# Normalise in two halves, weight loads before w2a, final product on two engines

### What is the reference?

```python
xn = _layernorm(x, axis=-1)
s = _L0_attn_ref(xn, ...)            # 16 heads, causal, [2048, 1024] per core
g = _silu(_L0_ffn_ref(xn, ...))      # DEPTH = 2 layers:
#   x = x + local_attention(...) @ wo
#   h = layernorm(shift_token(x)) * lg + lb
#   a, g = split(h @ w1 + b1, 2)     # w1: 1024 x 5460, HID = 2730
#   x = x + (a * gelu(g)) @ w2 + b2  # w2: 2730 x 1024
x = x + s * g
```

### What was edited?

Three edits. In the first stage the normalisation of a tile is two instructions of 512 columns in place of one of 1024, and a transpose waits only for the half that it reads. In each MLP half the loads of groups 0 and 1 of `w1` are issued ahead of `w2a` in place of behind it; the buffers and the sizes of the loads stay. In the last stage the products of odd chunks go to VectorE, those of even chunks stay on GpSimd.

```diff
--- before.py
+++ after.py
@@ -397,11 +397,16 @@
         if _lvl < 2:
             last_tile_tr[par] = t_nmr
             continue
-        t_xn = p.v(lambda e, xs=xs, sc=sc: e.tensor_scalar(out=xs, in0=xs,
-                                                           scalar1=stat[:, sc + 6:sc + 7],
-                                                           scalar2=stat[:, sc + 7:sc + 8],
-                                                           op0=ALU.mult, op1=ALU.add),
-                   waits=[t_nmr])
+        t_xn_h = []
+        for hf2 in range(2):
+            t_xn_h.append(p.v(lambda e, xs=xs, sc=sc, hf2=hf2: e.tensor_scalar(
+                out=xs[:, hf2 * 512:(hf2 + 1) * 512],
+                in0=xs[:, hf2 * 512:(hf2 + 1) * 512],
+                scalar1=stat[:, sc + 6:sc + 7],
+                scalar2=stat[:, sc + 7:sc + 8],
+                op0=ALU.mult, op1=ALU.add),
+                waits=[t_nmr]))
+        t_xn = t_xn_h[-1]
         if _lvl < 3:
             last_tile_tr[par] = t_xn
             continue
@@ -412,7 +417,7 @@
             b = bank_of(P1, bk * 512)
             t_tr = p.t(lambda e, xs=xs, c=c, pt=pt: e.transpose(
                 pt, xs[:, c * 128:(c + 1) * 128], id_f32[:, :]),
-                waits=[t_xn, tok_idf] + pw_waits([b]) +
+                waits=[t_xn_h[c // 4], tok_idf] + pw_waits([b]) +
                       (tok_guards if tt == 0 and c == 0 else []))
             pw_done([b], t_tr)
             tr_last = t_tr
@@ -1590,13 +1595,25 @@
 
             mid = ar.alloc(f"mid{l}_{hh}", [128, NHC * 1024], BF16)
             w2a_sb = ar.alloc(f"w2a_{l}{hh}", [128, 11 * 1024], BF16)
+            w1a = [ar.alloc(f"w1a{l}{hh}{jj}", [128, 8 * 512], BF16) for jj in range(2)]
+            w1g = [ar.alloc(f"w1g{l}{hh}{jj}", [128, 8 * 512], BF16) for jj in range(2)]
+            w1_rd = [None, None]
+            pre_w1 = {}
+            for gi2 in (0, 1):
+                g0b, gwb = (0, 128) if gi2 == 0 else (128, 128)
+                ta2 = p.gdma(lambda e, g0b=g0b, gwb=gwb, gi2=gi2, w1a=w1a: e.dma_start(
+                    out=vap(w1a[gi2], 0, [(gwb, 8), (1, gwb)]),
+                    in_=W["w1"][l, :, g0b:g0b + gwb].rearrange("(c p) m -> p c m", p=128)),
+                    chain=f"w1a{gi2}")
+                tg2 = p.gdma(lambda e, g0b=g0b, gwb=gwb, gi2=gi2, w1g=w1g: e.dma_start(
+                    out=vap(w1g[gi2], 0, [(gwb, 8), (1, gwb)]),
+                    in_=W["w1"][l, :, HID + g0b: HID + g0b + gwb].rearrange("(c p) m -> p c m", p=128)),
+                    chain=f"w1g{gi2}")
+                pre_w1[gi2] = (ta2, tg2)
             p.gdma(lambda e, w2a_sb=w2a_sb: e.dma_start(
                 out=vap(w2a_sb, 0, [(1024, 11), (1, 1024)]),
                 in_=W["w2"][l, 0:1408, :].rearrange("(c p) m -> p c m", p=128)),
                 chain="w2")
-            w1a = [ar.alloc(f"w1a{l}{hh}{jj}", [128, 8 * 512], BF16) for jj in range(2)]
-            w1g = [ar.alloc(f"w1g{l}{hh}{jj}", [128, 8 * 512], BF16) for jj in range(2)]
-            w1_rd = [None, None]
             glu_scr = ar.alloc(f"glu{l}{hh}", [128, 512], BF16, side="right")
             asc_scr = ar.alloc(f"asc{l}{hh}", [128, 2 * 512], BF16, side="right")
             asc_free = [None, None]
@@ -1608,14 +1625,19 @@
             prev_glu = None
             for gi, (g0, gw) in enumerate(groups):
                 jj = gi % 2
-                tok_wa = p.gdma(lambda e, g0=g0, gw=gw, jj=jj, w1a=w1a: e.dma_start(
+                if gi in pre_w1:
+                    tok_wa, tok_wg = pre_w1[gi]
+                else:
+                    tok_wa = None
+                tok_wa = tok_wa or p.gdma(lambda e, g0=g0, gw=gw, jj=jj, w1a=w1a: e.dma_start(
                     out=vap(w1a[jj], 0, [(gw, 8), (1, gw)]),
                     in_=W["w1"][l, :, g0:g0 + gw].rearrange("(c p) m -> p c m", p=128)),
                     waits=[w1_rd[jj]], chain=f"w1a{jj}")
-                tok_wg = p.gdma(lambda e, g0=g0, gw=gw, jj=jj, w1g=w1g: e.dma_start(
-                    out=vap(w1g[jj], 0, [(gw, 8), (1, gw)]),
-                    in_=W["w1"][l, :, HID + g0: HID + g0 + gw].rearrange("(c p) m -> p c m", p=128)),
-                    waits=[w1_rd[jj]], chain=f"w1g{jj}")
+                if gi not in pre_w1:
+                    tok_wg = p.gdma(lambda e, g0=g0, gw=gw, jj=jj, w1g=w1g: e.dma_start(
+                        out=vap(w1g[jj], 0, [(gw, 8), (1, gw)]),
+                        in_=W["w1"][l, :, HID + g0: HID + g0 + gw].rearrange("(c p) m -> p c m", p=128)),
+                        waits=[w1_rd[jj]], chain=f"w1g{jj}")
                 mw = []
                 off = 0
                 while off < gw:
@@ -1766,7 +1788,7 @@
             out=sg_scr[:, par * T:(par + 1) * T], in_=ych(c), func=AF.Silu,
             bias=0.0, scale=1.0),
             waits=y_ready + [sg_rd[par]])
-        t_m = p.g(lambda e, c=c, par=par: e.tensor_tensor(
+        t_m = (p.g if c % 2 == 0 else p.v)(lambda e, c=c, par=par: e.tensor_tensor(
             out=ych(c), in0=sg_scr[:, par * T:(par + 1) * T],
             in1=s_ld[:, par * T:(par + 1) * T], op=ALU.mult),
             waits=[t_si, t_s])
```

### What did one profiled run look like?

How to read it: one execution, slowest core, us unless ns; L and a number is a source line. 1 busy time by engine, 2 the same in 40 slices (tenths; PEclk the granted TensorE clock), 3 DMA queues, 4 the chain that set the end, 5 groups by cost and what they waited for, 6 DMA issues and landing times.

```text
span 3856.3 us, 41211 instructions; the slowest of 8 cores (3828.6 to 3856.3 us)
## 1 busy us (share of the span) xinstructions
PE 2799.0 (73%) x12144; PEld 1188.0 (31%) x12144; DVE 1244.2 (32%) x2606; ACT 1422.2 (37%) x2337; POOL 216.7 (6%) x208
## 2 busy tenths in 40 slices
PE   2476777777778767887397797786887839779743
PEld 1131122222223334442043343333444114334322
DVE  5457740000001664443610110274444531111112
ACT  1101336666663356761032032046774113113110
POOL 0000000000000310000000000040000000000030
PEclk9985687776678865558698998895555969889875
DMA  2401220000002200000174273200000046155134
GB/s 68 82 1 44 63 64 25 17 25 17 17 17 80 63 1 1 1 2 11 27 92 57 32 90 53 49 6 1 1 2 12 0 63 84 29 69 78 29 114 148
DMA packets 117340, 157.54 MB, mean 41 GB/s; under 512 B 31578, under 2 KB 84444, under 8 KB 116106
## 3 DMA queue, kind: packets, MB, share of 16 engines
q0 software_dynamic: 86624, 82.83, 15.4%
q1 hardware_dynamic: 30508, 72.08, 5.9%
HBM read 208.35 MB, written 29.36 MB: 62 GB/s over the span
## 4 chain that ended last, share of the span: by engine, by line
PE 51%; DVE 15%; DMA 12%; ACT 11%; issue 8%; POOL 1%; SPq 1%; DVEq 0%; ACTq 0%; POOLq 0%
PE P L1702 8%; PE P L1636 7%; PE P L1644 7%; PE P L921 4%; PE P L505 4%; PE P L873 4%; ACT pn L1345 3%; DVE misc L1341 3%; DMA w1a<-w 2%; DMA w2b<-w 2%; PE P L962 2%; PE P L1368 2%; PE P L1399 2%; DMA x_ld<-x 2%; PE P L1503 2%
## 5 line engine op out<-in xcount | busy, mean ns | idle before, releaser
L1636 PE MATMUL P<-hln,w1a 128*128 128x512 bf16 (+1 forms) x1408 | 339.4, 385 | 158.3 <-DMA w1a<-w 158.2
L887 ACT ACTIVATE ptb<-P,misc 128x1024 bf16<-128x1024 f32 (+7 forms) x384 | 322.7, 864 | 138.3 <-PE P L873 81.6
L1644 PE MATMUL P<-hln,w1g 128*128 128x512 bf16 (+1 forms) x1408 | 333.5, 380 | 9.5 <-DMA w1g<-w 6.6
L1655 ACT ACTIVATE asc<-P,lt_g 128x512 bf16<-128x512 f32 (+1 forms) x176 | 121.0, 687 | 555.4 <-PE P L1636 291.4
L1669 DVE TENSOR_TENSOR mid<-asc,glu 128x512 bf16<-128x512 bf16 (+1 forms) x176 | 74.8, 425 | 656.0 <-ACT glu L1662 656.0
L921 PE MATMUL P<-ptb,v 128*65 128x512 bf16 (+3 forms) x640 | 233.1, 437 | 34.8 <-DVE attnT L974 34.2
L873 PE MATMUL P<-qh,kh 96*128 96x512 bf16 (+3 forms) x640 | 216.1, 408 | 40.5 <-ACT ptb L887 28.6
L1636 PEld LDWEIGHTS P<-hln,w1a 128*128 128x128 bf16 (+1 forms) x1408 | 138.4, 99 | 332.0 <-issue 171.2
L1702 PE MATMUL P<-mid,w2a 128*128 128x512 bf16 x704 | 172.2, 395 | 90.7 <-DMA w2b<-w 90.7
L974 DVE TENSOR_TENSOR attnT<-P,bcn_sb 64x1024 bf16<-64x1024 f32 x32 | 39.0, 1217 | 613.2 <-ACT bcn_sb L968 613.2
L1353 ACT ACTIVATE pz<-pn,misc 128x640 bf16<-128x640 bf16 (+4 forms) x256 | 194.8, 761 | 98.4 <-DVE misc L1350 92.7
(11 more groups left out here) (204 smaller groups left out, 3670.8 us busy)
## 6 DMA issues: line engine op xcount, KB each, us to landing
w1a<-w POOLq DMA_DIRECT2D x16, 1024.0 KB, 11.9
w1g<-w POOLq DMA_DIRECT2D x16, 1024.0 KB, 16.3
w2a<-w POOLq DMA_DIRECT2D x4, 2816.0 KB, 21.7
w2b<-w POOLq DMA_DIRECT2D x4, 2560.0 KB, 19.5
xstage<-x SPq DMA_DIRECT2D x16, 512.0 KB, 3.3
s_scratch<-s_stage SPq DMA_DIRECT2D x32, 256.0 KB, 2.4
s_ld<-s_scratch SPq DMA_DIRECT2D x8, 1024.0 KB, 5.2
x_ld<-x SPq DMA_DIRECT2D x16, 512.0 KB, 4.0
```

The costliest lines, as they stand in the source:

```text
L887: ex = p.s(lambda e, pt=pt, off=off, lspan=lspan, pb=pb: e.activation(out=pt_sb[pb][:, 0:lspan], in_=pt[:, off:off + lspan], func=AF.Exp, ...
L1636: sla=sla, hlo=hlo, w1a=w1a: e.matmul(sla[0][0:wdt, sla[1]:sla[1] + 512], w1a[jj][:, k * gw + mi * 128: k * gw + mi * 128 + wdt], hln[:, k ...
L1644: slg=slg, hlo=hlo, w1g=w1g: e.matmul(slg[0][0:wdt, slg[1]:slg[1] + 512], w1g[jj][:, k * gw + mi * 128: k * gw + mi * 128 + wdt], hln[:, k ...
```

### What were the times without the change?

| | before |
|---|---|
| time, median of 5 | 3869.26 us (3857.99 to 4014.51) |
| profiled execution | time 3857.99 us, span of its slowest core (core 4) 3856.3 us |
| spans of the 8 cores | 3828.6 to 3856.3 us |
| PE busy | 2799.0 us (73%) |
| ACT busy | 1422.2 us (37%) |
| DVE busy | 1244.2 us (32%) |
| POOL busy | 216.7 us (6%) |
| HBM read, written | 208.35 MB, 29.36 MB |
| chain that ended last | PE 51%, DVE 15%, DMA 12%, ACT 11%, issue 8%, POOL 1% |

### What did the forecast say?

The prediction took TensorE's chain of waits to bound most of the kernel, VectorE's the first stage; 30, 5 and 6 us made 41 us off the profiled 3858, so 3817 us; it predicted 3818 us, range 3795 to 3848.

### What happened to the run time?

Run time went down by 0.84%.

| | before | after |
|---|---|---|
| median of all executions | 3866.4 us (44) | 3829.17 us (23) |
| ratio | | 0.9916, 95% interval 0.9898 to 0.9935 |
| profiled execution, slowest core | 3856.3 us (core 4) | 3827.5 us (core 0) |
| mean span of the 8 cores in the profile | 3843.0 us | 3805.0 us |
| DVE, POOL busy on that core | 1244.2, 216.7 us | 1262.1, 199.0 us |

A forecast was written before the change was run, and what follows sets the result against it.

The forecast's parts named there:

- 30 from the four MLP halves: Four MLP halves: loading groups 0 and 1 of w1 ahead of w2a saves 7.5 us of each half, 30 us for four.
- 5 from the first stage: First stage: normalisation split in two starts the first transpose some 0.35 us sooner, 16 times, 5 us.
- 6 from the last: Last stage: odd products move to VectorE, even chunks on GpSimd set the end, one product and some waiting less, 6 us.
- the order of the weight loads: MLP halves: with group 0 first on the queue, its load lands in about 5.9 us where 22.23 us stood.
- the 16 us per half: Start of each MLP half: the first matmul starts some 16 us sooner, but not all of that stays.
- group 2's load would then wait behind w2a: MLP halves: TensorE will wait for group 2, whose load queues behind w2a, so 7.5 us of some 16 us stays.
- 7.5 us per half: MLP halves: the gain that stays, put at 7.5 us of each half, from the time the queue stands empty.
- the time in which the queue stood empty: MLP half: queue empty from the landing at 2218.8 to the issue of group 2's loads at about 2228.
- the matmuls of groups 0 and 1 at 14 us: MLP halves: groups 0 and 1 hold only about 14 us of matmuls, after which TensorE waits for group 2.
- the price of a product on VectorE: Last stage: VectorE should need about 2.4 us for an odd product, which had taken 4.5 us.
- the even chunks on GpSimd set the pace: Last stage: the even chunks, still on GpSimd, set the end, with one product and some waiting less, 6 us.

### Why was the prediction right, and where its terms were off?

The prediction was faster by 41 us: 30 from the four MLP halves, 5 from the first stage, 6 from the last. Measured was 0.9916 of the time before (0.9898 to 0.9935), about 32 us.

**The main cause is the order of the weight loads, as forecast.** In the mean of the 32 halves of a profile (four on each of eight cores) the first matmul of a half began 21.6 us after the half's first request, with w2a ahead of it; it now begins after 5.4 us. With only this edit made, the mean of the eight spans fell from 3843.0 to 3809.4 us, against 3805.0 with all three, and the four halves from 726.9 to 702.2 us, against 700.0. The timings of that kernel leave the share wide: averaged over all cores it was 38 us faster on one chip and 24 us on another. With only the other two edits the ratio was 0.9979 (0.9945 to 1.0014).

**That only part of the 16 us per half would stay, and why, was right.** I said that group 2's load would then wait behind w2a. It did: it stood 14.7 to 18.4 us in the chain of the second half, on two neighbouring cores. In the mean of 32 halves TensorE starts 16.1 us sooner, sits idle 7.4 us more after that (12.6 us where it was 5.3), and is busy 2.0 us longer (156.9 us where it was 154.9); 6.7 us are left, (726.9 - 700.0) / 4. That the queueing costs the rest is shown: with w2a requested behind the loads of group 3 the halves fell on to 168.8 us in the mean and the kernel to 0.9824 of the time before (0.9808 to 0.9839), twice the gain.

**That 7.5 us per half came so near was in part luck.** I took what stays for the time in which the queue stood empty, and read it from the landing of group 0's first load, at 2218.8 us, to the request for group 2, at about 2228. The queue wasn't empty then. The last load of group 1, as it was issued, and its time to landing, core 4 before:

```profile
2199.17 0.90 POOL L1615 DMA_DIRECT2D w1g<-w  x1
```

```profile
w1g<-w POOLq DMA_DIRECT2D x1, 256.0 KB, 24.0
```

It landed at 2223.2 us, and in the mean of the 32 halves the queue stood empty for 3.9 us. What I left out made up for it: requested on the empty queue, group 2's first load took 6.9 us to land, while queued behind w2a it lands 3.6 us after w2a does. The five loads ahead of it are all in after 27.4 us in either order. Together 3.9 + 6.9 - 3.6 = 7.2 us, by which group 2 lands sooner (38.2 to 31.0 us after the half's first request). I had also put the matmuls of groups 0 and 1 at 14 us; they take about 16.

**The mis-sized term is the halves, on the core that sets the time.** I read one core and took its sum for all. The gain was shared unevenly between the cores of a pair (0-1, 2-3, 4-5, 6-7): the faster one went from 726.6 to 687.9 us for the four halves, 9.7 us each, the slower from 727.3 to 712.1 us, 3.8 us each. So of 30 us the slower core got 15. In the profile the slower core is the one that began its first half 5 to 9 us behind its neighbour. Its w2a took 27 to 29 us from issue to landing, the neighbour's 20 to 21, but most of that difference is the wait behind the four small loads of groups 0 and 1: these were in 14.5 us after the half's first request on the slower cores, 9.2 us on the faster and 10.1 us on one core alone, and w2a landed 16.2, 14.8 and 13.9 us after them. On one core alone all four halves took 169.6 to 170.1 us. That other cores' loads slow this one's is thus shown; that it is the neighbour's, rather than any other core's, rests on the pattern of the spans, a gap of over 20 us in 67 of 72 pairs where the kernel before had 1 in 52. The Trainium skill, "HBM Reference", section "Specifications (TRN2)", states that the two NeuronCores of a domain share its bandwidth, each getting about 358 GB/s when both stream. The pattern agrees with sharing. The share seen here is smaller: on core 1 the loads of the second half ran at 138 to 149 GB/s as written in bf16 from 2205.9 to 2220.9 us, where one core alone reached 212; read as fp32 that is twice as much, an estimate of 276 to 298 and of 424 GB/s. The rows don't show when the neighbour was loading.

**Two effects I had left out worked against each other.** The cores of a pair draw apart, by 15 to 23 us at the start of the third half (4 to 13 us before), so their w2b loads meet less: the median of w2b was 15.6 to 15.8 us on all cores where it took up to 19.5, and the stretches that hold it lost 3.8 and 4.5 us in the mean. With w2a requested behind the loads of group 3 the neighbours begin that half only 6 to 9 us apart, w2b takes up to 18.3 us again, and the same stretches are as long as before (307.6 and 748.2 us), which bears this out.

Against that, TensorE's clock falls to its lower level in the longer wait for group 2. The granted clock is the third figure from the end (1.00 is 2.4 GHz, 0.50 is 1.2 GHz). The first eight matmuls of group 2 in the second half of core 0, after the change and before it:

```profile
2228.49:2232.06 3.57, 3.57 (x9) 1.29 (x10) 0.00 (x0) 0.00 (x0) 0.00 (x0) 0.50 1.32 204
```

```profile
2230.17:2233.70 3.53, 3.53 (x9) 1.31 (x10) 0.00 (x0) 0.00 (x0) 0.29 (x1) 0.52 1.33 203
```

After the change the engine had been idle for 12.4 us, and the first and second run of eight took 3.57 and 2.84 us. Before it, after only 2.0 us of idle time, they took 3.55 and 1.75 us; at the full clock a run takes 1.73. So on this core most of the loss was there already and the longer wait adds 1.1 us. In the mean of 32 halves the first sixteen matmuls of group 2 take 6.1 us where they took 4.8.

**The first stage: right in the stage.** I forecast 5 us from normalising in two instructions; the first weight load behind the stage is issued 4.5 us sooner (144.6 to 140.1 us), and 3.9 us sooner with the two VectorE edits alone. A transpose starts 0.27 us sooner after the normalisation begins (0.79 us where it was 1.06), 4.3 us for 16 tiles; I had put it at 0.35. The stretch from there to the first MLP half was 2.9 us longer in the mean. Among the cores of one profile that stretch spreads by 7 to 25 us. In the three profiles of eight cores with this edit it is 1768.6 to 1771.9 us in the mean, in the two without it 1767.4 and 1766.8 us, which speaks for some of the gain being given back there and doesn't show it.

**The last stage: 6 us forecast, about 1 us found** (148.7 to 147.8 us in the mean of eight). The step that failed is what stands behind the products, which the forecast put at nothing; the price of a product on VectorE was low too. The products alone gained 4 us: they end 39.7 us after the first starts before and 35.8 us after. As forecast, the even chunks on GpSimd set the pace: the next one starts after GpSimd's 4.5 us and a load of some 5 us, whatever VectorE takes, so the first six products gained only 0.8 us and the last two 3.1 us. The loop behind them grew from 109.0 to 112.0 us. One part is in the timeline: the additions of the first output tile are also VectorE's, and with the last product in front of them they start behind it. Before, seven of the eight were done while GpSimd still multiplied, and the eighth 1.2 us after it; now the eighth is done 2.1 us after the last product, which makes 0.9 of the 3 us. What the rest is, was not tried.

As for the price, I took 2.4 us for a product on VectorE; it is 2.29 us only when GpSimd is idle. One that began 1.72 us before GpSimd's ended took 3.86 us, one that began 0.98 us before took 3.12 us: less the overlap, 2.14 us both times, and 2.14 to 2.15 us for all 29 products of the profile that overlap by over 0.5 us. So VectorE came forward hardly at all while GpSimd multiplied, and GpSimd's product stayed at 4.5 us. The two engines took turns; they didn't work side by side. The Trainium skill, "GPSIMD Engine Reference", section "1. Specifications", says that GpSimd shares its SBUF interfaces with VectorE and that VectorE instructions with two SBUF inputs contend; the trace agrees, with all the loss on VectorE. The last product, the only one whose time counts in full, took 3.0 us in the mean, so this cost 0.6 us.

### What carries over to other kernels?

Moving a small load ahead of a large one on the same queue moves the wait to the next small load behind the large one; look for what has slack, here w2a, which is not needed for some 170 us, and put it behind everything that is needed sooner. An interval in which a queue is said to be empty has to start at the last landing, not at the first. When a change makes transfers denser, read the spans of all cores and not one: the gain can go to the core that comes first while the time is that of its neighbour. An operation moved to an idle engine has to be priced beside what runs on the engine that it takes turns with, and with what it now stands in front of.

### What was not expected of the hardware?

- With the same program on all cores, one of two neighbours ran its MLP halves in 168.8 to 175.0 us (mean 172.0) and the other in 172.7 to 181.5 us (mean 178.0), at the same granted clock; alone, a core ran them in 169.6 to 170.1 us. The early core loses about 2 us of a half, the late one 8 us.
- A product of two fp32 tiles of 128x2048 took VectorE 2.29 us alone. Begun beside the same operation on GpSimd, it ended 2.14 to 2.15 us after GpSimd's did (3.12 us with 0.98 us of overlap, 3.86 us with 1.72 us), while GpSimd's 4.5 us did not change.
- TensorE restarted at the lower clock level (3.57 us for eight matmuls, 1.73 us later) when it had been idle for 8.9 us (core 1) or 12.4 us (core 0) ahead of group 2. Before the change a wait of 2.0 us ahead of group 2 was followed by 3.55 us for eight on core 0, while after 1.5 us of idle time ahead of the run that began at 2238.30 us core 4 kept its rate.
